# Summing the experts' results in DRAM with accumulating scatters instead of writing one row per choice and adding the rows later

## The chip, the cores and the metric

The kernel runs on one core of a Trainium2 chip. A core has five engines that work at the same time and wait for each other by semaphores: TensorE (PE: matmuls and transposes; its weight loads are listed as PEld), VectorE (DVE), ScalarE (ACT), GpSimd (POOL) and SyncE (SP, which here only issues transfers). Sixteen DMA engines move data between DRAM and SBUF. SP and ACT issue plain transfers; GpSimd issues the scatters, in which each of 128 rows goes to a DRAM row of its own that is named by an index in SBUF. The metric is the device time of one execution in microseconds (us); lower is better. The time of the kernel before is the median of 3 runs.

## The reference

The input x is 32 x 64 tokens of 256 floats (2048 tokens). Two layers follow; each is an attention block and a mixture of experts, both added to x. All arithmetic is float32.

```python
x = x + _L0_xattn_ref(_layernorm(x), ctx_2048, ctx_2048, W_q, W_k, W_v, W_o)   # 8 heads over the feature axis
x = x + _L0_ffn_ref(_layernorm(x), ...)    # 16 experts, 2 per token, and one shared expert
x = x + _L1_xattn_ref(_layernorm(x), ctx_2048, mask_BxS2_bk0)                  # one head, masked
x = x + _L1_ffn_ref(_layernorm(x), ...)    # 32 experts, 6 per token, and one shared expert
```

In the first mixture each token's result is the sum of its 2 chosen experts, each weighted by its probability; in the second it is the sum of 6 of 32, weighted by normalised sigmoid scores:

```python
probs = jax.nn.softmax(xt @ gate_w.T, axis=-1)
topw, topi = jax.lax.top_k(probs, K)                       # K = 2, E = 16
h = jax.nn.silu(xt @ W1.T + B1) * (xt @ W3.T + B3)         # for every expert
acc = acc + wcol[:, None] * (h @ W2.T + B2)
...
combine = jnp.sum(jax.nn.one_hot(topk_i, N_EXP) * topk_w[..., None], axis=1)   # 6 of 32
routed = jnp.einsum('tef,efd,te->td', jax.nn.silu(g) * u, wd, combine)
```

## The kernel before

The 2048 tokens are NT = 16 tiles of 128 tokens, one token a partition. The program is six phases in a row: `setup`, `attend_heads`, `experts` for layer 0, `attend_masked`, `experts` for layer 1 and `finish`. Between two phases all engines meet at a barrier. The running x stays in SBUF for the whole program (`m.x`, reached by `token_rows`).

Each phase gives every engine its own instruction stream in program order, written as a software pipeline (`pipeline`): `step` is called for each tile, and one step handles several tiles in different stages (`tile_of(u, j, -3)` is the tile three steps back). `pipeline(eng, step, tiles, unroll, lead, lag)` starts `lead` steps early and ends `lag` steps late; the middle is a hardware loop. An engine waits only at its own `wait_ge`, and everything behind that wait on the same engine waits too.

**attend_heads and attend_masked.** Each step normalises a tile, attends, normalises again and routes: it picks each token's experts and sends one copy of the token's row per choice (256 values, a destination and a weight) into its expert's list in DRAM, by a scatter on GpSimd (`router_pool_send`, L630: 2 sends a tile in layer 0, 6 in layer 1). It also computes the shared expert, whose result `shared_dve_add` (L800) adds to the tile in SBUF four steps after the tile's attention began. SP loads tokens, context and the experts' weights (`load_experts`) ahead of use. In `attend_heads` the last thing that SP issues is the load of the experts' biases (`bias_in`, 2816 KB, L1143); TensorE waits for it, with the weights, at the start of `experts`.

**experts.** The lists are worked through in tiles of 128 rows, 48 tiles in layer 0 and 128 in layer 1. For a tile SP loads 128 list rows (L1176), TensorE transposes them and computes gate and up, then down; ScalarE or VectorE scales the result by the weight into `y`, a ring of RING = 8 buffers. GpSimd then sends `y` by a scatter into `results` (L1350). `results` has one row for each token and choice, so no row is written twice. Rows that only fill up a tile have a destination beyond the end, and the bounds check of the scatter leaves them out. In the first 16 or 32 tiles SP also writes a tile of such rows behind the end of every list (L1186). The ring is also what lets GpSimd fall behind: a buffer of `y` is written again 8 tiles later, after its scatter has landed (`s_out[k]`).

**The sums.** In `attend_masked` SP loads the two result rows of each token (256 KB a tile, L1395), and VectorE adds them to x one after the other (L1561, L1565). `finish` does the same with the six rows of layer 1: a load of 768 KB a tile (L1696) into one of two buffers, four additions on VectorE (L1710 to L1716), and the store of the finished tile by ScalarE's queue (L1724). A buffer is loaded again when the first addition of the tile two back is done (`wait_reuse(sp, s_a, t, 2)`).

## Time and profile before

| | |
|---|---|
| median of 3 runs (824.38, 824.54, 1111.44) | 824.54 us |
| the profiled execution, its span from the first to the last instruction | 830.0 us |
| PE busy | 624.5 us, 75% |
| DVE busy | 453.6 us, 55% |
| ACT busy | 347.0 us, 42% |
| POOL busy | 345.4 us, 42% |
| moved by DMA | 114.31 MB, mean 138 GB/s |

The profile is one execution on the chip. Its own time is known by its span; the 5.46 us by which the span is above the median are 0.7%, and every duration below belongs to that execution. Busy times of engines overlap. A share of busy time over the whole span says little here, since the six phases have different limits: each has to be read by itself. An engine that is idle in a phase that another engine bounds costs nothing.

### The profile page before, as it was taken

The page shows a single profiled execution, that of the slowest core. Times are in us where ns is not written, and L with a number is a line of the kernel's source. Part 1 is how long each engine was busy: PE and PEld are TensorE (multiplying, and loading weights), DVE is VectorE, ACT ScalarE, POOL GpSimd, SP SyncE. Part 2 cuts the span into 40 slices and gives each one's busy share as a digit, 9 for nine tenths or more (in the row PEclk, how much of TensorE's full clock was granted, in tenths as well). Part 3 has the DMA queues.
Part 4 walks back from the last instruction along what each step waited for, and adds up shares of the span by engine and source line. Part 5 has one row for each costly group of instructions (what it writes and reads, how often), then busy time and mean ns, then how long its engine had stood idle before and what let it go on. Part 6 is the DMA issues. An engine that isn't in the chain of part 4 may idle for free. (4 is left out here: it accounts for less than half of the span.)

```text
span 830.0 us, 18448 instructions
## 1 busy us (share of the span) xinstructions
PE 624.5 (75%) x3914; PEld 515.9 (62%) x3915; DVE 453.6 (55%) x1943; ACT 347.0 (42%) x1012; POOL 345.4 (42%) x385
## 2 busy tenths in 40 slices
PE   2799999988489999924877778648798988988000
PEld 1578888867367677713766667537687877877000
DVE  2576666663244444434777775315455655556365
ACT  2677777752044444415555554113343433433000
POOL 4133333330013333320777777505555656656000
PEclk9999999995589999965787885659999999999555
DMA  6533333500063322126666762237755554343596
GB/s 169 156 105 102 100 101 97 195 29 14 17 175 123 102 83 59 50 75 189 202 207 218 227 201 88 89 102 212 231 162 159 166 148 137 94 109 97 214 289 219
DMA packets 81675, 114.31 MB, mean 138 GB/s; under 512 B 16413, under 2 KB 67420, under 8 KB 81506
## 3 DMA queue, kind: packets, MB, share of 16 engines
q1 hardware_dynamic: 64450, 77.75, 33.1%
q0 software_dynamic: 14592, 33.73, 11.0%
q10 hardware_dynamic: 2592, 2.36, 0.8%
q8 instruction: 15, 0.25, 0.1%
q14 instruction: 26, 0.21, 0.1%
HBM read 71.39 MB, written 48.68 MB: 145 GB/s over the span
## 5 line engine op out<-in xcount | busy, mean ns | idle before, releaser
L1350 POOL DMA_INDIRECT results<-moe_y,moe_result_places x176 | 172.6, 980 | 211.7 <-ACT moe_y L1273 96.4
L630 POOL DMA_INDIRECT lists<-route_rows,route_slot x128 | 126.6, 989 | 121.3 <-DVE route_slot L557 60.0
L1217 PE MATMUL bank<-w_in,moe_rowsT 128*128 x704 | 175.3, 373 | 0.0
L1231 PE MATMUL banks<-w_out,moe_hiddenT 96*128 (+1 forms) x448 | 126.1, 381 | 0.0
L1217 PEld LDWEIGHTS bank<-w_in,moe_rowsT 128*128 128x128 f32 x704 | 115.9, 195 | 12.9 <-issue 1.1
L1257 ACT ACTIVATE moe_rowsT<-bank 128x256 f32<-128x256 f32 x176 | 67.2, 382 | 130.7 <-PE bank L1210 130.6
L1312 DVE COPY moe_hiddenT<-bank 96x128 f32<-96x128 f32 (+1 forms) x176 | 56.5, 321 | 90.6 <-PE bank L1224 90.6
L737 PE MATMUL banks<-route_hT,sw_in 128*96 128x128 f32 (+1 forms) x640 | 95.3, 315 | 12.4 <-DVE x_all L800 12.4
L1210 PE MATMUL bank<-ident,moe_rows 128*128 128x128 f32 x352 | 70.7, 283 | 42.9 <-issue 24.9
L737 PEld LDWEIGHTS banks<-route_hT,sw_in 128*96 128x96 f32 (+1 forms) x640 | 88.6, 206 | 15.7 <-issue 15.7
L1210 PEld LDWEIGHTS bank<-ident,moe_rows 128*128 128x128 f32 x352 | 48.6, 145 | 69.2 <-issue 34.3
L1231 PEld LDWEIGHTS banks<-w_out,moe_hiddenT 96*128 96x128 f32 (+1 forms) x448 | 71.6, 191 | 7.8 <-issue 0.2
L1295 DVE TENSOR_TENSOR moe_gate_up<-bank,bias_in 128x352 f32<-128x352 f32 x48 | 25.2, 525 | 69.8 <-PE bank L1217 69.8
L1318 DVE TENSOR_SCALAR moe_y<-banks,moe_rows 128x256 f32<-128x256 f32 x128 | 61.5, 481 | 0.6 <-PE banks L1231 0.6
L791 PE MATMUL banks<-sw_out,shared_hidden 128*128 128x128 f32 (+1 forms) x320 | 58.5, 332 | 3.2 <-DVE shared_hidden L776 3.2
L1224 PE MATMUL bank<-ident,moe_hidden 128*96 128x128 f32 (+1 forms) x224 | 53.7, 275 | 0.6 <-DVE moe_hidden L1301 0.6
L791 PEld LDWEIGHTS banks<-sw_out,shared_hidden 128*128 128x128 f32 (+1 forms) x320 | 48.5, 229 | 8.1 <-DVE shared_hidden L776 3.6
L363 POOL TENSOR_TENSOR norm_rstd<-norm_var_eps,mhalf 128x2 f32<-128x2 f32 x37 | 26.6, 720 | 54.0 <-DVE norm_var_eps L352 53.4
L1267 ACT ACTIVATE moe_silu<-bank 128x96 f32<-128x96 f32 x128 | 32.2, 251 | 37.9 <-PE bank L1217 37.9
L619 ACT ACTIVATE route_rows<-norm_input 128x512 f32<-128x512 f32 (+1 forms) x32 | 33.6, 1051 | 29.3 <-DMA lists<-route_rows,route_slot 29.3
L1267 ACT ACTIVATE moe_silu<-moe_gate_up 128x176 f32<-128x176 f32 x48 | 16.8, 350 | 66.0 <-DVE moe_gate_up L1295 66.0
L1301 DVE TENSOR_TENSOR moe_hidden<-bank,moe_silu 128x96 f32<-128x96 f32 x128 | 31.8, 249 | 14.3 <-ACT moe_silu L1267 13.6
(176 smaller groups left out, 1006.2 us busy)
## 6 DMA issues: line engine op xcount, KB each, us to landing
moe_rows<-lists SPq DMA_DIRECT2D x176, 129.0 KB, 2.1
finish_results<-results SPq DMA_DIRECT2D x16, 768.0 KB, 5.1
lists<-zrow SPq DMA_DIRECT2D x48, 129.0 KB, 3.4
w_in<-in_wgu SPq DMA_DIRECT2D x16, 384.0 KB
w_in<-in_w SPq DMA_DIRECT2D x16, 352.0 KB
masked_results<-results SPq DMA_DIRECT2D x16, 256.0 KB, 2.7
w_out<-in_wd SPq DMA_DIRECT2D x16, 192.0 KB
w_out<-in_w SPq DMA_DIRECT2D x16, 176.0 KB
```

Of the source, the lines that this page charges most:

```text
L630: pool.indirect_dma_start(m.lists[r.l.n][:, :], bass.IndirectOffsetOnAxis(ap=r.slot[:, b, k:k + 1], axis=0), r.pay[:, b, k, :], None).then ...
L737: last = nc.tensor.matmul(bank[0:fs, c * P:(c + 1) * P], m.sw_in[s.l.n][:, d, half * s.l.fs + f0:half * s.l.fs + f0 + fs], r.hT[:, b, d, : ...
L791: last = nc.tensor.matmul(s.out[:, half, :], s.hid[0:fs, b, c, :], m.sw_out[l.n][0:fs, c, cols], start=(c == 0 and not l.bias), stop=(c == ...
L1210: last = nc.tensor.transpose(xT_ps[k % 2][:, c * P:(c + 1) * P], rows[:, k, c * P:(c + 1) * P], m.ident[:, :])
L1217: last = mm(gu_ps[k % 2][:, 0:2 * f], xT[:, k % 2, c, :], m.w_in[:, c, bass.ds(e * (2 * f), 2 * f)], start=(c == 0), stop=(c == DC - 1))
L1224: last = nc.tensor.transpose(hT_ps[k % 2][0:fc, c * P:(c + 1) * P], hid[:, k % 2, c * fc:(c + 1) * fc], m.ident[:, :])
L1231: last = mm(y_ps[k % 2][:, 0:D], hT[:, k % 2, c, :], w_out[:, c, bass.ds(e * D, D)], start=(c == 0), stop=(c == kc - 1))
L1257: nc.scalar.activation(xT[:, k % 2, :, :], xT_ps[k % 2][:, 0:D].rearrange("p (c n) -> p c n", c=DC), ACT.Copy).then_inc(s_xT, 1)
L1267: nc.scalar.activation(sil[:, k % 2, :], src, ACT.Silu).then_inc(s_sil, 1)
L1312: v.tensor_copy(hT[:, k % 2, :, :], hT_ps[k % 2][0:fc, 0:kc * P].rearrange("p (c n) -> p c n", c=kc)).then_inc(s_hT, 1)
L1318: v.tensor_scalar(y[:, k, :], y_ps[k % 2][:, 0:D], rows[:, k, WEIGHT:ROW], None, ALU.mult).then_inc(s_y, 1)
L1350: pool.indirect_dma_start(m.res[l.n][:, :], bass.IndirectOffsetOnAxis(ap=dest[:, k, :].bitcast(U32), axis=0), y[:, k, :], None, bounds_che ...
```

## The change

Each token gets one row in each of several sum arrays in DRAM: 2 arrays in layer 0 and 4 in layer 1, each of 2048 rows and 128 more that nobody reads. The scatter of a finished expert tile adds into an array (`compute_op=ALU.add`) instead of writing. Tile t goes to array t mod 2 or t mod 4, and GpSimd waits before a send until the send to the same array before it has landed, since two tiles can hold the same token. There is no bounds check any more: rows that only fill up a tile are added to the 128 spare rows. Array 0 starts as x itself: when a tile's shared expert is added, SP stores the tile there (`store_sum`). The other arrays start as zeros, which SP writes during `attend_heads` (`zero_sums`), four stores of 128 KB a tile. The later phases load the arrays (2 or 4 loads of 128 KB a tile) and add them; `finish` has four buffers instead of two and two additions a tile instead of four.

```diff
+        self.sums = 2 if n == 0 else 4
...
+def zero_sums(eng, m, t):
+
+    for l in LAYERS:
+        for i in range(1, l.sums):
+            eng.dma_start(m.sums[l.n][i][bass.ds(t * P, P), :], m.zeros[:, 0:D]).then_inc(m.sem_zero_sums, 16)
+
+
+def zero_sums_count():
+    return 16 * NT * sum(l.sums - 1 for l in LAYERS)
+
+
+def store_sum(eng, m, l, t, s_stored):
+    eng.dma_start(m.sums[l.n][0][bass.ds(t * P, P), :], token_rows(m, t)).then_inc(s_stored, 16)
+
...
                         load_experts(sp, m, a, l, t)
-
-                pipeline(sp, step, NT, 2, 2, 0)
+                        zero_sums(sp, m, t)
+                    t5, _b, _u = tile_of(u, j, -5)
+                    if exists(t5, NT):
+                        sp.wait_ge(sh.s_x, t5 + 1)
+                        store_sum(sp, m, l, t5, s_stored)
+
+                pipeline(sp, step, NT, 2, 2, 6)
                 sp.dma_start(m.bias_in[:, :], a["b13"].rearrange("(o n) -> o n", o=1).to_broadcast([P, 16 * 352])).then_inc(s_bias, 16)
+                sp.wait_ge(s_stored, 16 * NT)
...
                     pool.wait_ge(s_y, t + 1)
                     pool.wait_ge(s_dest, t + 1)
+                    before, at, turn = tile_of(u, j, -l.sums, RING)
+                    if not isinstance(t, int) or before >= 0:
+                        pool.wait_ge(s_out[at], (turn + 1) * 16)
                     hold(pool, m)
-                    pool.indirect_dma_start(m.res[l.n][:, :], bass.IndirectOffsetOnAxis(ap=dest[:, k, :].bitcast(U32), axis=0),
-                                            y[:, k, :], None, bounds_check=l.out_rows - 1, oob_is_err=False).then_inc(s_out[k], 16)
-
+                    pool.indirect_dma_start(m.sums[l.n][k % l.sums][:, :], bass.IndirectOffsetOnAxis(ap=dest[:, k, :].bitcast(U32), axis=0),
+                                            y[:, k, :], None, compute_op=ALU.add).then_inc(s_out[k], 16)
+
+                pool.wait_ge(m.sem_zero_sums, zero_sums_count())
                 pipeline(pool, send, n, RING, 0, 0)
...
                     wait_reuse(sp, s_sum, t, 2)
-                    sp.dma_start(res[:, b, :], m.res[0][bass.ds(t * (P * l0.top), P * l0.top), :].rearrange("(p k) d -> p (k d)", k=l0.top)).then_inc(s_res[b], 16)
+                    for i in range(l0.sums):
+                        sp.dma_start(res[:, b, i * D:(i + 1) * D], m.sums[0][i][bass.ds(t * P, P), :]).then_inc(s_res[b], 16)
...
-                def add_first(t, b, u):
-                    dve.wait_ge(s_res[b], u * 16 + 16)
-                    v.tensor_tensor(token_rows(m, t), token_rows(m, t), res[:, b, 0:D], ALU.add).then_inc(s_add, 1)
-
-                def add_second(t, b):
-                    dve.wait_ge(s_add, t + 1)
-                    v.tensor_tensor(token_rows(m, t), token_rows(m, t), res[:, b, D:2 * D], ALU.add).then_inc(s_sum, 1)
+                def add_sums(t, b, u):
+                    dve.wait_ge(s_res[b], u * 32 + 32)
+                    v.tensor_tensor(token_rows(m, t), res[:, b, 0:D], res[:, b, D:2 * D], ALU.add).then_inc(s_sum, 1)
...
-                    wait_reuse(sp, s_a, t, 2)
-                    sp.dma_start(res[:, b, :], m.res[1][bass.ds(t * (P * l.top), P * l.top), :].rearrange("(p k) d -> p (k d)", k=l.top)).then_inc(s_res[b], 16)
-
-                pipeline(sp, load, NT, 2, 0, 0)
+                    t, b, _u = tile_of(u, j, 0, FR)
+                    wait_reuse(sp, s_d, t, FR)
+                    for i in range(l.sums):
+                        sp.dma_start(res[:, b, i, :], m.sums[1][i][bass.ds(t * P, P), :]).then_inc(s_res[b], 16)
+
+                pipeline(sp, load, NT, FR, 0, 0)
...
+                    v.tensor_tensor(res[:, b, 0:2, :], res[:, b, 0:2, :], res[:, b, 2:4, :], ALU.add).then_inc(s_a, 1)
                     dve.wait_ge(s_a, t + 1)
...
+                    v.tensor_tensor(token_rows(m, t), res[:, b, 0, :], res[:, b, 1, :], ALU.add).then_inc(s_d, 1)
```

Not shown: `attend_masked` gets the same `store_sum` at the end of SP's step and the same lag of 6; FR = 4 is the number of buffers in `finish`; `setup` makes the tile of zeros on VectorE and gives every choice the token's own number as its destination, and every fill-up row 2048 and more.

On SP, at the end of `attend_heads`, the stream before ends with the last weights and the load of the biases (each row is a transfer, written as destination, source and shape):

```order
L1128 DMA context<-in_ctx 128x256
L218 DMA w_in<-in_w13 128x2x352
L220 DMA w_out<-in_w2 88x2x256
L1143 DMA bias_in<-in_b13 128x5632
L840 UNCONDITIONAL_BRANCH
```

and now with four stores of zeros and the stores of the last seven tiles in front of the biases:

```order
L1149 DMA context<-in_ctx 128x256
L220 DMA w_in<-in_w13 128x2x352
L222 DMA w_out<-in_w2 88x2x256
L229 DMA sums0_1<-zeros 128x256
L229 DMA sums1_1<-zeros 128x256
L229 DMA sums1_2<-zeros 128x256
L229 DMA sums1_3<-zeros 128x256
L237 DMA sums0_0<-x_all 128x256 x7
L1169 DMA bias_in<-in_b13 128x5632
L861 UNCONDITIONAL_BRANCH
```

Each of the seven stores waits for its tile's shared expert, so the load of the biases now stands behind the last addition of the phase.

On GpSimd, in the loop of `experts` for layer 0, two sends and what stands around them before (semaphores are printed under the name that their slot had first: `route0_w4` is here `s_y`, `route0_w2` is `s_dest`):

```order
L1350 DMA results0<-moe0_y,moe0_result_places 4096x256 [waits route0_w2,route0_w4] x8
L98 UNCONDITIONAL_BRANCH
L98 ISA
L1350 DMA results0<-moe0_y,moe0_result_places 4096x256 [waits route0_w2,route0_w4]
L1347 REGISTER_ALU
```

and now:

```order
L98 UNCONDITIONAL_BRANCH
L98 ISA
L1378 REGISTER_ALU [waits route0_w4,route0_w2]
L1380 DMA sums0_0<-moe0_y,moe0_result_places 2176x256 [waits route0_negm]
L1374 REGISTER_ALU
L1380 DMA sums0_1<-moe0_y,moe0_result_places 2176x256 [waits route0_idx,route0_w2,route0_w4]
L1374 REGISTER_ALU
L1378 ISA [waits route0_w4,route0_w2]
L1380 DMA sums0_0<-moe0_y,moe0_result_places 2176x256 [waits norm0_normed_h]
```

Each send has a third wait (here `route0_negm`, `route0_idx` and `norm0_normed_h`: the landing of the send two tiles back), and the sends alternate between `sums0_0` and `sums0_1`.

On SP, the first loads of `finish` and the head of its loop, before:

```order
L1689 UNCONDITIONAL_BRANCH [waits barrier_Pool_Activation_PE_DVE_SP_release]
L1696 DMA finish_results<-results1 128x1536 x2
L98 UNCONDITIONAL_BRANCH
L98 ISA
L1696 ISA [waits constants_made]
L1696 DMA finish_results<-results1 128x1536
```

and now, from the fourth tile's loads on:

```order
L1727 DMA finish_results<-sums1_0 128x256
L1727 DMA finish_results<-sums1_1 128x256
L1727 DMA finish_results<-sums1_2 128x256
L1727 DMA finish_results<-sums1_3 128x256
L98 UNCONDITIONAL_BRANCH
L98 ISA
L1727 ISA [waits norm0_rstd_done]
L1727 DMA finish_results<-sums1_0 128x256
L1727 DMA finish_results<-sums1_1 128x256
```

Where one transfer of 128 x 1536 floats stood there are four of 128 x 256, and four tiles are under way instead of two. The wait ahead of a loop's load is the release of its buffer: `constants_made` is printed for `s_a`, `norm0_rstd_done` for `s_d`.

## Rows read from the trace of the kernel before

**Rows 1.** Busy time by stretch: start:end, length, each engine, clock, DMA share, GB/s.

```profile
40.00:166.00 126.00, 123.37 (x1054) 105.25 (x1052) 87.49 (x408) 95.44 (x301) 41.28 (x48) 1.00 0.38 116
...
400.00:480.00 80.00, 61.76 (x424) 53.54 (x423) 59.04 (x319) 44.56 (x121) 61.00 (x65) 0.82 0.70 219
...
560.00:615.00 55.00, 46.85 (x279) 40.37 (x278) 29.06 (x124) 19.52 (x62) 31.33 (x32) 0.97 0.72 209
615.00:752.00 137.00, 124.01 (x767) 108.06 (x766) 79.95 (x340) 54.01 (x170) 80.25 (x83) 1.00 0.46 135
...
774.00:830.00 56.00, 0.00 (x0) 0.00 (x0) 34.15 (x64) 0.00 (x0) 0.00 (x0) 0.50 0.79 262
```

**Rows 2.** The chain that ended last, in `finish`: start, us, what.

```profile
774.36 4.15 DMA finish_results<-results
...
779.52 0.42 DVE x_all L1712
...
792.94 0.97 DVE finish_sums L1710
...
827.25 0.43 DVE x_all L1716
```

**Rows 3.** DMA queues: packets, MB, share (q1 SP, q0 GpSimd, q10 ACT).

```profile
q1 hardware_dynamic: 64450, 77.75, 33.1%
q0 software_dynamic: 14592, 33.73, 11.0%
q10 hardware_dynamic: 2592, 2.36, 0.8%
```

**Rows 4.** Order of time, 128 KB context load and TensorE's use of it.

```profile
17.68 0.43 SPq L1128 DMA_DIRECT2D context<-in_ctx  x1
...
23.33 0.42 PE L852 MATMUL bank<-w_attention,norm_queries 128*128 128x128 f32 x1
```

**Rows 5.** Transfers by issue: count, KB each, us to landing.

```profile
moe_rows<-lists SPq DMA_DIRECT2D x176, 129.0 KB, 2.1
```

**Rows 6.** The same load of `context` at 17.7 us: issue to landing.

```profile
DMA to landing us min/median/max: 4.1/4.1/4.1
```

**Rows 7.** Busy time while `bias_in` is moved.

```profile
150.00:154.00 4.00, 3.99 (x35) 3.57 (x34) 2.60 (x8) 2.70 (x9) 1.27 (x2) 1.00 0.99 422
```

**Rows 8.** Order of time, end of `attend_heads`, start of layer 0's experts.

```profile
218.99 0.42 DVE L800 TENSOR_TENSOR x_all<-banks,x_all 128x256 f32<-128x256 f32 x1 [4.76 <-PE banks L791]
...
226.76 0.35 SPq L1176 DMA_DIRECT2D moe_rows<-lists  x1
...
228.98 0.69 PE L1210 MATMUL bank<-ident,moe_rows 128*128 128x128 f32 x2 [6.07 <-DMA moe_rows<-lists]
```

**Rows 9.** Order of time, GpSimd's sends, layer 0's experts.

```profile
239.58 1.00 POOL L1350 DMA_INDIRECT results<-moe_y,moe_result_places  x1 [29.79 <-ACT moe_y L1273]
242.05 0.99 POOL L1350 DMA_INDIRECT results<-moe_y,moe_result_places  x1 [1.48 <-ACT moe_y L1273]
...
359.19 0.98 POOL L1350 DMA_INDIRECT results<-moe_y,moe_result_places  x1 [0.30 <-issue]
```

**Rows 10.** Order of time, GpSimd's sends, layer 1's experts.

```profile
560.36 1.00 POOL L1350 DMA_INDIRECT results<-moe_y,moe_result_places  x1 [24.16 <-DVE moe_result_places L1307]
...
751.04 0.98 POOL L1350 DMA_INDIRECT results<-moe_y,moe_result_places  x1 [2.90 <-DVE moe_y L1318]
...
767.83 0.98 POOL L1350 DMA_INDIRECT results<-moe_y,moe_result_places  x1 [0.30 <-issue]
769.11 0.98 POOL L1350 DMA_INDIRECT results<-moe_y,moe_result_places  x1 [0.30 <-DMA results<-moe_y,moe_result_places]
```

**Rows 11.** Landing of the scatters into `results`, 238 to 360 us.

```profile
DMA to landing us min/median/max: 2.1/2.4/3.9
```

**Rows 12.** The same, 580 to 615 us.

```profile
DMA to landing us min/median/max: 2.4/3.9/4.9
```

**Rows 13.** Order of time, GpSimd's sends into the lists, `attend_masked`.

```profile
431.58 0.98 POOL L630 DMA_INDIRECT lists<-route_rows,route_slot  x1 [0.30 <-issue]
```

More of the change, by code:

```diff
@@ L175, in program @@
         m.lists = [nc.dram_tensor(f"lists{l.n}", (l.list_rows, ROW), F32, kind="Internal").ap() for l in LAYERS]
-        m.res = [nc.dram_tensor(f"results{l.n}", (l.out_rows, D), F32, kind="Internal").ap() for l in LAYERS]
+        m.sums = [[nc.dram_tensor(f"sums{l.n}_{i}", (TOKENS + P, D), F32, kind="Internal").ap() for i in range(l.sums)] for l in LAYERS]
         m.sem_weights = [sem("loaded_moe0"), sem("loaded_moe1")]
@@ L181, in program @@
         m.sem_zero_lists = sem("zero_lists")
+        m.sem_zero_sums = sem("zero_sums")
+        m.zeros = sb("zeros", [P, 2 * D])
         setup(nc, m, a)
@@ L298, in _ @@
                 v.memset(m.w_att[:, :, :], 0.0).then_inc(s_zero, 1)
+                v.memset(m.zeros[:, :], 0.0).then_inc(s_zeros, 1)
                 for l in LAYERS:
@@ L835, in attend_heads @@
         s_y, s_x1 = sem("y_ps"), sem("x1_done")
+        s_stored = sem("tokens_stored")
         BH = P // HC
@@ L1383, in attend_masked @@
         s_res = [sem("results_even"), sem("results_odd")]
-        s_add, s_sum = sem("first_added"), sem("all_added")
+        s_sum = sem("all_added")
+        s_stored = sem("tokens_stored")
         s_qT, s_qT_sb, s_kT_sb, s_sc, s_sm, s_filled, s_max, s_exp = (
@@ L1415, in step @@
                         load_experts(sp, m, a, l, t1)
-                pipeline(sp, step, NT, 2, 2, 0)
+                    t5, _b, _u = tile_of(u, j, -5)
+                    if exists(t5, NT):
+                        sp.wait_ge(sh.s_x, t5 + 1)
+                        store_sum(sp, m, l, t5, s_stored)
+                pipeline(sp, step, NT, 2, 2, 6)
+                sp.wait_ge(s_stored, 16 * NT)
             @block.tensor
@@ L1680, in sem @@
             return m.phase.take("finish_" + name)
-        res = ctx.enter_context(nc.sbuf_tensor("finish_results", [P, 2, l.top * D], F32))
-        part = ctx.enter_context(nc.sbuf_tensor("finish_sums", [P, 2, 3 * D], F32))
-        s_res = [sem("results_even"), sem("results_odd")]
-        s_a, s_b, s_c, s_d = sem("six_to_three"), sem("three_to_two"), sem("two_to_one"), sem("summed")
+        FR = 4
+        res = ctx.enter_context(nc.sbuf_tensor("finish_results", [P, FR, l.sums, D], F32))
+        s_res = [sem(f"results{i}") for i in range(FR)]
+        s_a, s_d = sem("four_to_two"), sem("summed")
         s_out = sem("stored")
@@ L1704, in step @@
                 def step(u, j):
[L1705 to L1718 removed]
+                    t, b, r = tile_of(u, j, 0, FR)
+                    dve.wait_ge(s_res[b], r * (16 * l.sums) + 16 * l.sums)
+                    v.tensor_tensor(res[:, b, 0:2, :], res[:, b, 0:2, :], res[:, b, 2:4, :], ALU.add).then_inc(s_a, 1)
+                    dve.wait_ge(s_a, t + 1)
+                    v.tensor_tensor(token_rows(m, t), res[:, b, 0, :], res[:, b, 1, :], ALU.add).then_inc(s_d, 1)
+                pipeline(dve, step, NT, FR, 0, 0)
             @block.scalar
```

28 lines of the change are left out of this document (6 added, 22 removed).

## The prediction

> **What bounds the kernel now.** The stages have different limits, so I read first the busy time by stretch [rows 1], to see which engine is full in which stage. `attend_heads` is TensorE's: 123.37 of 126 us. In `attend_masked` (400 to 480) no engine is full by its busy time, but GpSimd is with the gap after each send (worked out below). Layer 1's experts are near TensorE, 124.01 of 137 us, and GpSimd has 80.25 us in 83 sends. In `finish` the three compute engines PE, ACT and POOL do nothing, the DMA engines are busy for 0.79 and DVE for 34 of 56 us. Then I read the chain that ended last [rows 2]: it alternates between a load of 768 KB and the first addition, 0.97 us, from 774.36 to the last addition's end at 827.68. So `finish` takes 53.3 us and is one load after another; that is the place where fewer bytes are worth time. Elsewhere the change adds transfers and waits, and the question is what hides them.
>
> The sum is made against the profiled span of 830.0 us. The median of the runs is 824.54, so 5.46 us lower; I take the differences over to the median as they are.
>
> **finish: loads and additions.** Before, 768 KB a tile in 6 KB runs. Now 4 loads of 128 KB in 1 KB rows, with four tiles under way. VectorE does one addition of 128 x 512 and one of 128 x 256. The second costs 0.42 us, and the first lies between 0.42 and the 0.97 of 128 x 768, so about 0.7; with two waits 1.2 us a tile, 19 us in all. Two things can set the pace. (1) The DMA engines: a tile is 512 loaded rows and 128 stored ones, 640/16 = 40 packets an engine. Packets of about 1 KB cost between 41 ns (q10: 0.8% of 830 us on 16 engines over 2592 packets) and 68 ns (q1, 33.1% over 64450, mean 1.2 KB) [rows 3]. That is 1.64 to 2.72 us a tile, 26 to 43.5 us for 16. (2) SP's issue: a back-to-back transfer occupies SP for about 0.43 us [rows 4], with the step to the next about 0.5: 4 x 0.5 = 2.0 us a tile, 32 us. The two are close, I take 2.2 us a tile, 35 us, nearer to the packets in the middle of (1) and above (2). To that come the landing of the last load, 2.1 us [rows 5], and 1.2 us of additions: 38.3 us against 53.3, so **-15 us**. With 32 us of issue it is -18, with 43.5 us of packets -6.5. What is late next here is SP or the DMA engines, not VectorE.
>
> The Trainium skill (DMA: Bandwidth & Descriptors, Rules for kernel authors) speaks against this edit: it wants 1 MiB or more in a transfer and says that under 64 KB one pays mostly overhead, and here 768 KB become four of 128 KB. The trace disagrees as far as it goes, since loads of 129 KB land after 2.1 us while the next are already issued [rows 5].
>
> **attend_heads: zeros and stores.** 64 stores of zeros (512 KB a tile) and 16 of x. In the steady part the DMA engines are at 0.38 [rows 1]; 640 rows add 40 packets x 46 ns = 1.84 us an engine to a step of 10.5 us (GpSimd's 48 operations there are four a step), so 0.38 becomes 0.55, and TensorE stays the bound. Without that cover it would be 16 x 1.84 = 29 us. Each `store_sum` waits on SP for a tile's shared addition, and behind it on SP stand the next step's loads; these are used two steps later, so nothing is late. At the start it is tighter. The context of tile 1 is issued at 17.68, lands 4.1 us later, at 21.8, and TensorE uses it at 23.33 [rows 4, 6], a slack of 1.5 us. Ahead of it now stand four stores of zeros: 4 x 0.47 = 1.9 us of issue, or 32 packets x 46 ns = 1.5 us of data, which partly overlap. It is late by 0 to 3.4 - 1.5 = 1.9 us; I take **+0.5**.
>
> **bias_in behind the last store.** Before, the load was issued while tiles were still being worked on; now it is issued after the last shared addition, which ends at 219.41 [rows 8]. 128 x 22.5 KB = 2.88 MB at 422 GB/s, the rate while it was moved [rows 7], take 6.8 us, with issue and landing about 9.3: it lands near 229. TensorE's first transpose of layer 0's experts starts at 228.98, for rows issued at 226.76 [rows 8]. These rows now queue behind the biases. Bounds: 0, if the load is through by 227, and at two thirds of that rate another 3.4; I take **+0.7**.
>
> **The sends: a third wait and an addition.** Before, a send is 0.98 us of GpSimd, and 1.28 back to back with the gap of 0.30. In layer 0 the sends go from 239.58 to 359.19, 47 steps of 2.545 us [rows 9]; in layer 1 from 560.36 to 769.11, 127 steps of 1.644 us [rows 10]. The new wait binds when an accumulating scatter takes longer from issue to landing than two steps of layer 0 (5.1 us) or four of layer 1 (6.6 us). Behind the wait stand the next sends, and after 8 tiles whoever refills `y`. The trace shows no accumulating scatter. From below its landing is that of a plain one, 2.4 us [rows 11]; from above I add a whole load from DRAM ahead of the write, 2.1 us less 0.34 of issue: 4.2 us. I take 3.2, because the eight rows of an engine need not wait for each other. In the first 32 tiles of layer 1 plain ones take 3.9, at most 4.9 [rows 12], so up to 5.7 to 6.6 us against 6.6: just enough. So the wait costs **0** in both. Where a last scatter ends a stage, its longer landing shows: twice 0.8 (0 to 1.8 each), **+1.6**.
>
> What passes through the DMA engines: a plain scatter is 11.0% of 830 us over 304 scatters [rows 3], 0.30 us of every engine. With the read of the target 0.6, at most 0.9. In layer 1's first 32 tiles 0.72 of 1.68 us are taken already [rows 1], 1.21 us; 1.51 fits, 1.81 doesn't, and costs 32 x 0.13 = 4 us. After that 0.46 of 1.65 leaves room. The Trainium skill (Collectives: The Full Stack, The bandwidth ceiling: the fold count and why AG ≠ RS ≠ AR) says that an addition in a DMA engine needs two source reads on one ring and runs at about half the rate of a copy; no row here shows one, and by it the scatter would be 0.6 us and the sum the same.
>
> GpSimd's own time for the send is the price that the trace shows least. The lists' sends without a bounds check take 0.98 like these [rows 13], so dropping the check brings nothing. I take 0.98 again, with 0.05 more for the third wait (bounds 0.98 and double, as for two sends): from 751.04 on the 15 last sends are back to back [rows 10], so **+1**. Before that layer 1 has 1.64 us a tile for 1.28, and layer 0 more.
>
> **attend_masked.** VectorE has one addition of 0.42 us less a tile, SP one more load and one store. A step is six sends and one small operation of GpSimd: 65 operations in 80 us [rows 1] make 8.6 us a step, and six times 0.98 with a gap of 0.30 [rows 13] are 7.7 of them, the small operation most of the rest. So GpSimd is full and covers the gain and the loss: **0**. If it were not, 16 x 0.42 = 7 us could come back.
>
> **Sum:** -15 + 0.5 + 0.7 + 1.6 + 1 = -11.2. 830.0 becomes 818.8, and the median 824.54 becomes **813.3**. The bounds of these terms give 824.54 - 18 = 806.5, and on the other side -6.5 + 1.9 + 3.4 + 3.6 + 4 + 1 = +7.4, so 832.
>
> **Rivals.**
> (A) Slower: GpSimd needs longer for an accumulating send, since it has to describe a read of the target as well as a write. Place: layer 1's experts. It decides from 1.34 us (1.64 less the gap of 0.30); each tenth beyond costs 128 x 0.1 = 12.8 us, so from 1.43 us the gain is gone. At 1.6 us it costs 34 us (847), at double, 1.96, 80 us (893). For it: the work may grow with the number of descriptors. Against it: a row of 258 floats with no check and one of 256 with a check cost the same 0.98, so much of it looks fixed.
> (B) Landing: if the rows of a scatter are added one after another and it lands after 6 us instead of 3.2, layer 0 steps at 3.05 instead of 2.545: 47 x 0.5 = +24 us, and about 837; at 7 us 860. Against it: 2.4 us for a plain one, of which 0.3 is data.
> (C) `finish` doesn't gain: its loads of 1 KB rows move at the pace of before, 3.3 us a tile. Then -15 falls away and the time is 828. For it: DMA is at 0.79 already [rows 1]; against it: a third fewer bytes to load. The rule on transfer sizes in the Trainium skill (DMA: Bandwidth & Descriptors, Rules for kernel authors) points this way.
> (D) More gain: `finish` at -18 and a start, a bias load and stage ends that are hidden altogether: 806 or a little less.
>
> **How the numbers follow.** Forecast with its bounds 0.60, A 0.15, B 0.10, C 0.08, D 0.07. A measurement of this kernel tells about 2% from no change, 16.5 us: 808.0 and 841.0. Faster than 808 are D and the lower end of the forecast: 0.12. Slower than 841 are the most of A and half of B, with something for costs that I don't see: 0.23. Within 2%: 0.65. The range reaches from 806 to 850: it holds the forecast, C, half of B and a third of A.
>
> **What would show it.** In `finish` 35 to 40 us from first load to last addition, and the chain through SP's issue or a load, not through the additions. In layer 1's experts sends at about 1.0 us and 1.64 us a tile; in layer 0 2.5 us. Scatters landing after about 3.2 us. TensorE's first transpose in layer 0 within 1 to 2 us of its old distance from the last shared addition. I am wrong if GpSimd is busy for more than 1.4 us a send, if GpSimd's idle time before a send is put down to an earlier scatter's landing, or if `finish` still takes 50 us.

## The result and the profile after

The kernel after takes **848.79 us** (median of four runs, 845.60 to 853.95) against 827.89 us for the kernel before, measured beside it: a ratio of 1.027, with a 95% interval of 1.023 to 1.032. The forecast was 813.3 us, within 2%; the kernel became slower by more than that. (The run of 1111.44 us counts in the median of before, but not in the ratio.)

The profiled execution of after is the lowest of its four, 845.60 us with a span of 843.8 us, and that of before, with a span of 830.0, lies above its median; the spans differ by 13.8 us, the medians by 20.9. The two traces, cut at events that both have, put the 13.8 us here (differences before rounding):

| stretch | before, us | after, us | forecast | measured |
|---|---|---|---|---|
| start to the last shared addition of `attend_heads` | 219.0 | 218.1 | +0.5 | -0.9 |
| to TensorE's first transpose of layer 0's experts | 10.0 | 13.3 | +0.7 | +3.3 |
| to the first send | 10.6 | 10.5 | 0 | -0.1 |
| layer 0, first to last send | 119.6 | 121.0 | 0 | +1.4 |
| to the first load of the masked phase | 7.4 | 8.8 | +0.8 | +1.5 |
| to the last shared addition of the masked phase | 170.5 | 165.4 | 0 | -5.1 |
| to TensorE's first transpose of layer 1's experts | 13.6 | 14.1 | 0 | +0.5 |
| to the first send | 9.7 | 9.3 | 0 | -0.4 |
| **layer 1, first to last send** | **208.8** | **236.7** | **+1** | **+28.0** |
| to the first load of `finish` | 5.2 | 6.6 | +0.8 | +1.4 |
| `finish` | 53.3 | 37.5 | -15 | -15.8 |

One line outweighs all that `finish` won. The busy time by stretch of the kernel after, which answers to [rows 1] (columns as there; the stretch of `finish` has moved):

```profile
40.00:166.00 126.00, 123.20 (x1051) 105.05 (x1049) 87.19 (x404) 95.29 (x299) 41.23 (x48) 1.00 0.50 150
240.00:360.00 120.00, 116.64 (x551) 84.26 (x549) 57.78 (x186) 50.30 (x138) 71.46 (x46) 1.00 0.63 103
560.00:615.00 55.00, 45.84 (x283) 39.55 (x282) 29.11 (x125) 19.80 (x63) 45.16 (x29) 1.00 1.02 201
615.00:752.00 137.00, 118.19 (x686) 97.22 (x685) 78.25 (x305) 48.43 (x153) 114.73 (x74) 1.00 0.88 143
804.00:842.00 38.00, 0.00 (x0) 0.00 (x0) 17.87 (x32) 0.00 (x0) 0.00 (x0) 0.50 0.88 273
```

In 615 to 752 GpSimd went from 80.25 us in 83 sends to 114.73 us in 74: 0.97 to 1.55 us for one, and 74 tiles instead of 83 in the same time. The rest of these 137 us is the gap of 0.30 after each send: 74 x 1.85 = 137. GpSimd is full, and TensorE fell from 124.01 to 118.19. The sends in order of time in layer 0 and layer 1, which answer to [rows 9, 10]:

```profile
241.89 1.60 POOL L1380 DMA_INDIRECT sums<-moe_y,moe_result_places  x1 [33.59 <-ACT moe_y L1300]
...
362.93 1.55 POOL L1380 DMA_INDIRECT sums<-moe_y,moe_result_places  x1 [0.52 <-issue]
560.49 1.61 POOL L1380 DMA_INDIRECT sums<-moe_y,moe_result_places  x1 [23.59 <-DVE moe_y L1345]
...
693.06 1.56 POOL L1380 DMA_INDIRECT sums<-moe_y,moe_result_places  x1 [0.30 <-issue]
694.92 1.55 POOL L1380 DMA_INDIRECT sums<-moe_y,moe_result_places  x1 [0.30 <-issue]
...
797.21 1.55 POOL L1380 DMA_INDIRECT sums<-moe_y,moe_result_places  x1 [0.30 <-issue]
```

The idle time in brackets tells which wait counts: it is 0.30 ahead of nearly every send of layer 1, the gap that every send has, so no wait for an earlier scatter shows there. 236.72 us over 127 steps are 1.864 us each. Layer 0 has the same 1.55 us but 2.55 us a tile for it, and loses 1.4 us.

The DMA queues, which answer to [rows 3]: q0 has 31488 packets instead of 14592 and takes 28.7% instead of 11.0%.

```profile
q1 hardware_dynamic: 87490, 86.15, 35.6%
q0 software_dynamic: 31488, 40.00, 28.7%
```

The end of `attend_heads` in order of time, which answers to [rows 8]: the biases are issued right behind the last shared addition, the first list rows 6.5 us later, and TensorE starts 13.3 us after that addition instead of 10.0. What it waits for is shown in experiment 6.

```profile
218.06 0.42 DVE L820 TENSOR_TENSOR x_all<-banks,x_all 128x256 f32<-128x256 f32 x1 [4.73 <-PE banks L811]
...
218.90 0.43 SPq L1169 DMA_DIRECT2D bias_in<-in_b  x1
225.38 0.35 SPq L1203 DMA_DIRECT2D moe_rows<-lists  x1
...
231.38 1.09 PE L1237 MATMUL bank<-ident,moe_rows 128*128 128x128 f32 x4 [9.40 <-issue]
```

The chain that ended last, in `finish`, which answers to [rows 2]. It runs through SP's issue of the loads and reaches a load and the additions only at the last tile:

```profile
803.84 0.34 SPq L1727
804.22 0.43 SPq L1727
...
836.33 0.38 SPq L1727
836.81 3.29 DMA finish_results<-sums
840.12 0.70 DVE finish_results L1738
840.96 0.42 DVE x_all L1740
```

### The profile page after: what moved, and what is told of

Its sections match the earlier page's. It is cut to its first block and busy times, and to the rows that moved or that the text cites. A ratio compares the mean times of both kernels' runs of the same rounds, so it can differ in the third digit from the quotient of the medians.

```text
span 843.8 us, 18531 instructions
## 1 busy us (share of the span) xinstructions
PE 625.2 (74%) x3914; PEld 507.5 (60%) x3915; DVE 443.2 (53%) x1896; ACT 346.8 (41%) x1012; POOL 446.0 (53%) x385
## 3 DMA queue, kind: packets, MB, share of 16 engines
q0 software_dynamic: 31488, 40.00, 28.7%
## 5 line engine op out<-in xcount | busy, mean ns | idle before, releaser
L1380 POOL DMA_INDIRECT sums<-moe_y,moe_result_places x176 | 273.6, 1555 | 144.5 <-ACT moe_y L1300 58.6
L1258 PE MATMUL banks<-w_out,moe_hiddenT 96*128 (+1 forms) x448 | 128.8, 387 | 0.0
L1244 PEld LDWEIGHTS bank<-w_in,moe_rowsT 128*128 128x128 f32 x704 | 115.4, 194 | 13.8 <-issue 2.0
L757 PE MATMUL banks<-route_hT,sw_in 128*96 128x128 f32 (+1 forms) x640 | 92.3, 308 | 12.4 <-DVE x_all L820 12.4
L757 PEld LDWEIGHTS banks<-route_hT,sw_in 128*96 128x96 f32 (+1 forms) x640 | 85.5, 200 | 15.6 <-issue 15.6
L811 PE MATMUL banks<-sw_out,shared_hidden 128*128 128x128 f32 (+1 forms) x320 | 55.3, 319 | 3.2 <-DVE shared_hidden L796 3.2
L811 PEld LDWEIGHTS banks<-sw_out,shared_hidden 128*128 128x128 f32 (+1 forms) x320 | 45.7, 217 | 7.8 <-DVE shared_hidden L796 3.6
L1251 PEld LDWEIGHTS bank<-ident,moe_hidden 128*96 128x96 f32 (+1 forms) x224 | 27.8, 125 | 30.8 <-DVE moe_hidden L1328 17.4
```

Of the source, the lines that this page charges most:

```text
L757: last = nc.tensor.matmul(bank[0:fs, c * P:(c + 1) * P], m.sw_in[s.l.n][:, d, half * s.l.fs + f0:half * s.l.fs + f0 + fs], r.hT[:, b, d, : ...
L811: last = nc.tensor.matmul(s.out[:, half, :], s.hid[0:fs, b, c, :], m.sw_out[l.n][0:fs, c, cols], start=(c == 0 and not l.bias), stop=(c == ...
L1244: last = mm(gu_ps[k % 2][:, 0:2 * f], xT[:, k % 2, c, :], m.w_in[:, c, bass.ds(e * (2 * f), 2 * f)], start=(c == 0), stop=(c == DC - 1))
L1251: last = nc.tensor.transpose(hT_ps[k % 2][0:fc, c * P:(c + 1) * P], hid[:, k % 2, c * fc:(c + 1) * fc], m.ident[:, :])
L1258: last = mm(y_ps[k % 2][:, 0:D], hT[:, k % 2, c, :], w_out[:, c, bass.ds(e * D, D)], start=(c == 0), stop=(c == kc - 1))
L1380: pool.indirect_dma_start(m.sums[l.n][k % l.sums][:, :], bass.IndirectOffsetOnAxis(ap=dest[:, k, :].bitcast(U32), axis=0), y[:, k, :], Non ...
```

## The experiments

Theory T says that the addition makes GpSimd's own work for a send longer, and that this work sets the pace of layer 1's experts. Its rivals are the form of the send, a full queue, and the wait for the earlier scatter.

**1. The addition alone taken out.**

```diff
-   y[:, k, :], None, compute_op=ALU.add).then_inc(s_out[k], 16)
+   y[:, k, :], None).then_inc(s_out[k], 16)
```

> The kernel after with its sends into the sum arrays as plain writes: the addition alone is left out, so the output holds one expert's result for each array instead of the sum. Arrays, zeros, stores, third wait, missing bounds check and finish stay. Theory T (the addition makes GpSimd's own work for a send longer, 0.98 to 1.555 us, and the longer send bounds layer 1's experts): the send is 0.98 us again, layer 1's sends take about 209 us from first to last instead of 236.7, and the kernel takes 848.8 - 28 = about 821 us, 0.99 of the kernel before. Rival F (the form of the send apart from the addition does it: no bounds check, a third wait, fill-up rows that are written now): the send stays at 1.55 us and the time at 849 us. Rival W (the wait for the earlier scatter paces the stage): the time falls as with T, but because landings are shorter, and idle time ahead of sends in the kernel after would have been put down to landings; the send itself stays at 1.55 us.

Measured: 815.00 us, ratio to before 0.986 (0.976 to 0.995). The first send of layer 1, one in the middle and the last, in order of time:

```profile
560.24 0.96 POOL L1380 DMA_INDIRECT sums<-moe_y,moe_result_places  x1 [23.09 <-DVE moe_y L1345]
...
694.25 0.96 POOL L1380 DMA_INDIRECT sums<-moe_y,moe_result_places  x1 [0.30 <-DVE moe_result_places L1334]
...
766.68 0.96 POOL L1380 DMA_INDIRECT sums<-moe_y,moe_result_places  x1 [0.30 <-DMA sums<-moe_y,moe_result_places]
```

206.4 us instead of 236.7, and 33.8 us less in all. The third wait, the missing check and the fill-up rows are still in this kernel, so F falls. W asks for a send that stays at 1.55 us, so it falls for this kernel too; experiment 5 comes back to it. q0 has 14592 packets again.

**2. Every fourth send with the addition.**

```diff
-   y[:, k, :], None, compute_op=ALU.add).then_inc(s_out[k], 16)
+   y[:, k, :], None, **(dict(compute_op=ALU.add) if k % 4 == 0 else {})).then_inc(s_out[k], 16)
```

> The kernel after, in which only tiles 0, 4, 8, ... are sent with the addition and the other three of four as plain writes (most of the summing is left out). Theory T: the duration goes by the kind of the send, 1.555 us with the addition and 0.98 us without, although both go through the same queue; a mean tile of layer 1 is (1.555 + 3 x 0.98) / 4 + 0.30 = 1.42 us of GpSimd, below the 1.644 us of before, so layer 1 takes about 209 us and the kernel about 821 us. Rival Q (a send is long because the queue or the DMA engines behind it are full, by three times as many packets as before): with a quarter of the additions the queue is no longer full, so both kinds are alike, near 0.98 us.

Measured: 818.65 us (one run), layer 1 in 209.1 us. Four sends in a row:

```profile
692.69 0.96 POOL L1380 DMA_INDIRECT sums<-moe_y,moe_result_places  x1 [0.31 <-issue]
695.71 1.61 POOL L1380 DMA_INDIRECT sums<-moe_y,moe_result_places  x1 [2.05 <-DVE moe_y L1345]
697.62 0.98 POOL L1380 DMA_INDIRECT sums<-moe_y,moe_result_places  x1 [0.30 <-DVE moe_y L1345]
698.90 0.96 POOL L1380 DMA_INDIRECT sums<-moe_y,moe_result_places  x1 [0.30 <-issue]
```

The send with the addition is long even after GpSimd has waited 2.05 us for `y`, and those right behind it are short. A queue that is full would not know which is which. Q falls.

**3. The bounds check back.**

```diff
-   y[:, k, :], None, compute_op=ALU.add).then_inc(s_out[k], 16)
+   y[:, k, :], None, bounds_check=TOKENS - 1, oob_is_err=False, compute_op=ALU.add).then_inc(s_out[k], 16)
```

> The kernel after with the bounds check back in the accumulating send, so that rows that only fill up a tile are not added to the spare rows (4096 of 16384 rows of layer 1's sends, 2048 of 6144 of layer 0's). Nothing of the result is left out. Theory T with a cost for every row of the send, moved or not: the send stays at 1.55 us and layer 1 at 237 us; the DMA share of its middle falls from 0.88 towards 0.75, and the time stays within 0.5% of 849 us. Rival P (only rows that are moved cost GpSimd time): a quarter fewer rows in layer 1 take a quarter of the 0.58 us that were added, 1.41 us a send, so layer 1 takes about 219 us and the kernel about 831 us. Rival Q (a full queue): fewer packets shorten the send in the same way, and more in layer 0, where a third of the rows goes, than in layer 1.

Measured: 849.81 us, ratio 1.027 (1.017 to 1.037), the send 1.55 us, layer 1 236.1 us. The middle of layer 1:

```profile
615.00:752.00 137.00, 119.70 (x685) 98.42 (x684) 77.50 (x303) 48.14 (x152) 114.73 (x74) 0.99 0.76 127
```

The DMA share falls from 0.88 to 0.76, as forecast, and GpSimd's 74 sends take the same 114.73 us. A row that isn't moved costs GpSimd what a moved one costs, so P falls, and the DMA engines are not what paces the stage.

**4. Sends of half the rows.**

```diff
-   bass.IndirectOffsetOnAxis(ap=dest[:, k, :].bitcast(U32), axis=0), y[:, k, :], None, compute_op=ALU.add)
+   bass.IndirectOffsetOnAxis(ap=dest[0:64, k, :].bitcast(U32), axis=0), y[0:64, k, :], None, **(dict(compute_op=ALU.add) if l.n else {}))
```

> The kernel after with sends of the first 64 rows of a tile alone, as plain writes in layer 0 and with the addition in layer 1 (half of the results and layer 0's sums are left out). Whole sends are 0.96 us plain and 1.555 us with the addition; the DMA queue has 48 and 144 packets for them (14592 and 31488 packets in all). Theory N (the time goes by the packets that GpSimd describes, 0.006 us each on top of about 0.67 us): 32 packets plain and 80 with the addition, so 0.87 and 1.16 us; layer 1 is then 1.46 us of GpSimd a tile, below the 1.644 of before, and takes about 209 us. Rival M (the addition costs a fixed amount for a send, whatever its size): 1.555 less what a plain send saves by half its rows, so 1.4 to 1.55 us, and layer 1 stays above 220 us.

Measured: 834.63 us (one run), layer 1 in 218.6 us. A plain send of layer 0 and two with the addition in layer 1:

```profile
250.70 0.90 POOL L1380 DMA_INDIRECT sums<-moe_y,moe_result_places  x1 [1.62 <-DMA sums<-moe_y,moe_result_places]
...
652.07 1.41 POOL L1380 DMA_INDIRECT sums<-moe_y,moe_result_places  x1 [0.30 <-DVE moe_y L1345]
653.78 1.41 POOL L1380 DMA_INDIRECT sums<-moe_y,moe_result_places  x1 [0.30 <-DMA sums<-moe_y,moe_result_places]
```

N, which I had thought the better one, falls: the packets came out as it says (17920 in all), the durations did not. 64 rows less save 0.06 us plain and 0.14 us with the addition. By a straight line through the two sizes, which is an estimate, a send costs 0.84 us and 0.0009 a row plain, 1.27 us and 0.0022 a row with the addition: of the 0.59 us that the addition adds to a whole send 0.43 would be the same for any size. What GpSimd does in that time no run shows. The kernel is also a third point for T. GpSimd's time a tile with the gap, times 127, is 1.26 x 127 = 160 us in experiment 1, 1.43 x 127 = 181 in experiment 2, 1.71 x 127 = 217 here and 1.86 x 127 = 236 after. The stage took 206.4, 209.1, 218.6 and 236.7: something else near 207 us until GpSimd is longer, then GpSimd.

**5. Two arrays instead of four in layer 1.**

```diff
-        self.sums = 2 if n == 0 else 4
+        self.sums = 2
...
-                    v.tensor_tensor(res[:, b, 0:2, :], res[:, b, 0:2, :], res[:, b, 2:4, :], ALU.add).then_inc(s_a, 1)
-                    dve.wait_ge(s_a, t + 1)
```

> The kernel after with two sum arrays in layer 1 instead of four; nothing of the result is left out. A send now waits for the send two tiles back. Theory T (GpSimd's own time for the send paces layer 1): two sends take 2 x 1.86 = 3.72 us, and an accumulating scatter lands 2.4 to 2.8 us after its issue over most of the stage, so the stage stays at 237 us, except in its first 32 tiles, where landings of up to 4.4 us can cost at most 16 x 0.7 = 11 us. Finish loads half as much: a tile is 256 loaded and 128 stored rows, 24 packets an engine or two issues of SP of 0.5 us, 1.0 to 1.6 us, so about 24 us instead of 37.5. In all 849 - 13 + (0 to 11) = 836 to 847 us. Rival W (the waits for earlier scatters pace the stage): every pair of tiles waits for a landing, idle time before sends is put down to an earlier scatter all through the stage, and it takes well over 250 us.

Measured: 901.12 us, ratio 1.088 (1.082 to 1.094). `finish` went to 22.0 us, as forecast, but layer 1 to 307.8 us, which is W's outcome. Four sends in order of time:

```profile
690.34 1.55 POOL L1380 DMA_INDIRECT sums<-moe_y,moe_result_places  x1 [0.59 <-DVE moe_result_places L1334]
692.84 1.55 POOL L1380 DMA_INDIRECT sums<-moe_y,moe_result_places  x1 [0.95 <-DVE moe_result_places L1334]
695.02 1.55 POOL L1380 DMA_INDIRECT sums<-moe_y,moe_result_places  x1 [0.62 <-DVE moe_result_places L1334]
697.49 1.55 POOL L1380 DMA_INDIRECT sums<-moe_y,moe_result_places  x1 [0.92 <-DVE moe_result_places L1334]
```

And the scatters issued from 650 to 750 us, in the view of transfers by issue (count, us to landing):

```profile
sums<-moe_y,moe_result_places POOLq DMA_INDIRECT x43, 3.8
```

So with two arrays the wait for the earlier scatter paces the stage at about 2.4 us a tile, and with four (4 x 1.86 = 7.4 us from a send to the next into its array, and 0.30 us of idle time ahead of nearly every send) it doesn't. Neither theory held for every number of arrays; T holds for the four of this change.

**6. The biases ahead of the last stores.**

```diff
+                        if isinstance(t, int) and t == NT - 1:
+                            sp.dma_start(m.bias_in[:, :], ...).then_inc(s_bias, 16)
...
                 pipeline(sp, step, NT, 2, 2, 6)
-                sp.dma_start(m.bias_in[:, :], ...).then_inc(s_bias, 16)
```

> The kernel after with one step undone: the load of the experts' biases is issued behind the last experts' weights and zeros, ahead of the last seven stores of x, as it was placed before. Theory: the rows of layer 0's experts no longer queue behind the biases, and the distance from the last shared addition of attend_heads to TensorE's first transpose of layer 0's experts goes from 13.3 back to about 10 to 10.5 us; 3 us less in all, so 846 us. Rival: the distance stays at 13 us because the first rows come late for another reason (the last store of x, which must land before the phase ends), and nothing is gained; or the biases now collide with loads of the last tiles, and attend_heads ends later by as much.

Measured: 847.13 us, ratio 1.021 (1.010 to 1.031), which overlaps that of the kernel after. The same rows as above:

```profile
224.27 0.42 DVE L820 TENSOR_TENSOR x_all<-banks,x_all 128x256 f32<-128x256 f32 x1 [4.76 <-PE banks L811]
...
231.59 0.35 SPq L1204 DMA_DIRECT2D moe_rows<-lists  x1
...
233.68 0.69 PE L1238 MATMUL bank<-ident,moe_rows 128*128 128x128 f32 x2 [5.49 <-DMA moe_rows<-lists]
```

The distance is 9.4 us instead of 13.3, so the late biases cost 3.9 us there. They are not a wait for rows queued behind them, as the expectation has it. By the semaphores of the trace after, the biases landed at 228.01 and the first rows at 228.37, 3.0 us before the transpose. TensorE waits at the start of `experts` for the biases themselves, and only behind that wait does its sequencer read the table that names the expert of each tile, here before and after (duration in ns; first and last start):

```profile
L108 PEldq TENSOR_LOAD <-tab x1: 2825/2825/2825, 224.9 to 224.9; - x1
L108 PEldq TENSOR_LOAD <-tab x1: 3289/3289/3289, 228.0 to 228.0; - x1
```

In the kernel before, and in this experiment (from 230.20, 2.87 us), the read runs while the first rows are on their way, and the rows end the wait; in the kernel after it starts with the landing of the biases, and 3.29 us later TensorE starts.

In this execution `attend_heads` itself ended 6.2 us later. That is no collision with the biases: they were issued at 148.15, and the tiles up to 170 us keep their steps of 10.5 us. The step that is longer lies where the granted clock falls, here in 178 to 184 us (0.50) and in the kernel after only behind 190 (1.00 in the same stretch). In total the gain can't be told from this scatter.

**7. More buffers in `finish` of the kernel before.**

```diff
-        res = ctx.enter_context(nc.sbuf_tensor("finish_results", [P, 2, l.top * D], F32))
+        res = ctx.enter_context(nc.sbuf_tensor("finish_results", [P, 4, l.top * D], F32))
...
-                    wait_reuse(sp, s_a, t, 2)
+                    wait_reuse(sp, s_a, t, 4)
```

> The kernel before with four buffers instead of two in finish, nothing else. It tells what of the 15.8 us that finish won comes from loads that are further ahead, and what from fewer bytes. Theory B (bytes): finish moves 12 MB in and 2 MB out at 262 GB/s now, with the DMA engines at 0.79; four buffers bring them towards 1.0, 332 GB/s, so 53.3 becomes about 44 us, and the kernel 816 us, 0.989 of before. Rival S (a load is held up by its own 6 KB runs or by the additions, not by the two buffers): finish stays at 53 us and the time within 0.3% of before. Rival L (latency alone: with enough loads ahead bytes don't matter): finish goes to 38 us as in the kernel after, and the time to 810 us.

Measured: **811.38 us, ratio 0.981 (0.975 to 0.987)**: faster than both kernels. `finish` takes 39.7 us. Its busy time, which answers to the last of [rows 1]:

```profile
767.00:807.00 40.00, 0.00 (x0) 0.00 (x0) 33.05 (x64) 0.00 (x0) 0.00 (x0) 0.50 0.91 364
```

364 GB/s instead of 262: the DMA engines no longer run dry between loads. S falls. The time is nearer to L than to B, but neither names what sets the pace now. The chain that ended last is VectorE's, tile after tile; its last tile:

```profile
804.50 0.96 DVE finish_sums L1710
805.59 0.42 DVE x_all L1712
806.01 0.34 DVE finish_sums L1713
806.38 0.43 DVE x_all L1716
```

The first rows are there 4.2 us after the first load is issued, and from then on the four additions of 16 tiles fill the 35.5 us to the end, 2.2 us a tile. So with four buffers VectorE bounds this `finish`, and the 364 GB/s are what it takes in, not what the DMA engines can move.

**8. Fewer buffers in `finish` of the kernel after.**

```diff
-        FR = 4
+        FR = 2
```

> The kernel after with two buffers instead of four in finish; nothing of the result is left out. With before (two buffers, 53.3 us), before with four buffers (39.7 us) and after (four buffers, 37.5 us) it completes the four cases. Theory D (the depth won it, since with two buffers a load waits for the additions of the tile two back and the DMA engines run dry meanwhile): finish goes to 45 to 53 us and the kernel to about 860 us. Rival B (fewer bytes won it): finish stays at 37 to 40 us.

Measured: 860.61 us (one run), `finish` 48.8 us. Its chain, a load of 3.0 us, two additions and SP's four issues in turn, every two tiles:

```profile
845.67 0.41 SPq L1727
846.18 3.05 DMA finish_results<-sums
849.25 0.70 DVE finish_results L1738
850.08 0.43 DVE x_all L1740
850.69 0.33 SPq L1727
```

With 53.3, 39.7, 48.8 and 37.5 us the four cases are complete. Two more buffers win 13.6 us with six rows a token and 11.3 with four; a third fewer bytes and half the additions win 4.5 us with two buffers and 2.2 with four. So `finish` gained by the buffers, which do not need the sums. The 2.2 us are no price of the bytes: at four buffers VectorE's four additions set the pace before and SP's issue of four loads after.

**9. Sums in layer 0 alone.** Layer 0, the masked phase and the early biases from the kernels above, layer 1 as before, four buffers in `finish` as in experiment 7:

```diff
+                    if l.n == 0:
+                        pool.indirect_dma_start(m.sums[l.n][k % l.sums][:, :], ..., compute_op=ALU.add).then_inc(s_out[k], 16)
+                    else:
+                        pool.indirect_dma_start(m.res[1][:, :], ..., bounds_check=l.out_rows - 1, oob_is_err=False).then_inc(s_out[k], 16)
```

> A mixture: layer 0 as in the kernel after (two sum arrays, accumulating sends, one addition a tile in the masked phase), layer 1 as before (one row for each choice, plain sends with a bounds check), four buffers in finish, and the biases loaded ahead of the last stores. Nothing of the result is left out. Theory T: layer 1's sends are 0.98 us again and the stage takes 209 us; layer 0 keeps its 121 us, since 1.86 us a send fits into its 2.55 us a tile; the masked phase keeps the 5 us that it won; the start has one store of zeros a tile instead of four; finish is 44 us. In all 825.4 + 1.4 - 5 - 9 = about 813 us, 0.985 of before. Rival: the masked phase's 5 us came from stores or loads that moved, not from the addition, or finish gains nothing; then 817 to 826 us.

Measured: 818.92 us, ratio 0.988 (0.982 to 0.993). Layer 1 took 206.6 us, layer 0 121.0, `finish` 39.6, as expected of them. But it is 7.5 us longer than experiment 7: the sums of layer 0 bring nothing, although GpSimd has room for them there. In the two profiled executions the masked phase (165.1 us against 167.1) gives little back, and the sends of layer 0 (121.0 against 119.4) and the landing of their last scatter cost 1.6 and 1.4 us. The largest part, 5.6 us, lies in `attend_heads`, which ended at 224.9 us instead of 219.3; whether its stores cause that stays open.

**10. A second addition in the masked phase.**

```diff
+                def add_again(t, b):
+                    dve.wait_ge(s_add, t + 1)
+                    v.tensor_tensor(res[:, b, 0:D], res[:, b, 0:D], res[:, b, D:2 * D], ALU.add).then_inc(s_sum, 1)
```

> The kernel after with a second addition of 128 x 256 on VectorE in each step of the masked phase, at the place where the kernel before had its second one; its result goes into a buffer that nobody reads, so nothing of the output is left out. Over the runs so far, the time from the first load of sums to the last shared addition is 164.1 to 168.3 us (mean 165.8 of eight) with one addition, and 170.5 and 167.1 us in the two with two. Theory V (VectorE's additions are on the path of that phase): 169 to 171 us. Rival G (GpSimd's six sends a tile set its pace, and the difference is scatter between executions): 164 to 168 us, as in the others.

Measured: 852.31 us (one run). From the first load to the last shared addition:

```profile
378.73 1.76 SPq L1428 DMA_DIRECT2D masked_results<-sums  x4
...
543.00 0.42 DVE L820 TENSOR_TENSOR x_all<-banks,x_all 128x256 f32<-128x256 f32 x1 [1.25 <-PE banks L811]
```

164.3 us with the second addition in it, as short as any without. In this run VectorE's additions are not on that path, and V falls.

## Why the prediction was wrong, step by step

- **The step that failed is "GpSimd's own time for the send ... I take 0.98 again".** I called it the price that the trace shows least, gave it bounds of 0.98 and double, and put only +1 into the sum and its upper end. It is 1.555 us, above the 1.4 us that the prediction itself named as the sign of being wrong, and layer 1's sends took 28.0 us more. Rival A named the place, the point from which it decides (1.34 us) and, for 1.6 us, 847 us; by its price 1.555 us make 128 x 0.215 = 27.5 us. It got 0.15. The bounds of the forecast's own terms end at 832; the range up to 850 holds the measured time only because it was drawn to take in part of the rivals. The row that I held against it, two plain sends alike with and without a check [rows 13], speaks of checks and of row lengths. It said nothing of the addition. Experiment 3 shows that the check changes nothing in a send with the addition (1.55 us either way), and experiment 1 that the addition does. A's reason, that GpSimd has to describe a read of the target too, is not shown: by experiment 4 most of the longer time does not go with the rows, and its cause inside GpSimd stays open.
- **finish -15: measured -15.8, for another reason in part.** The size and the chain through SP's issue came as forecast: the 64 loads were issued in 33.0 us, against 32. But the prediction put the gain down to fewer bytes and did not price the four buffers apart; experiments 7 and 8 give 11 to 14 us to the buffers and 2 to 5 to the rest. At like DMA shares (0.91 and 0.88) 364 GB/s were moved with loads of 768 KB and 273 with loads of 128 KB. The Trainium skill (DMA: Bandwidth & Descriptors, Rules for kernel authors) wants large transfers. The trace agrees, but the rows became shorter too, 1 KB instead of 6, and no run takes the two apart. What the four small loads a tile cost `finish` here is SP's time to issue them, which set its pace.
- **bias_in +0.7: measured +3.3**, and 3.9 by experiment 6, at and beyond the upper bound of 3.4. The load itself came as forecast, landing 9.1 us after its issue against 9.3. The wait was wrong: the prediction let rows queue behind the biases, but the rows were there in time. TensorE waits for the biases, and behind that wait stands its read of the table of experts, 3.29 us, a term that the sum does not have.
- **Stage ends +1.6: measured 2.9**, 1.5 and 1.4. With plain writes (experiment 1) both ends are back at 7.5 and 5.4 us, so it is the longer landing of the addition.
- **The landing, 3.2 us: 3.8 us** in the steady part (experiment 5), inside the bounds; but the next send into the array starts another 0.8 to 0.9 us later, which the sum left out. The new wait cost nothing in layer 1 with four arrays and next to nothing in layer 0, so B didn't happen; with two arrays in layer 1 the wait does bind.
- **A scatter on the DMA engines, "0.6, at most 0.9" us of each engine: about 1.12.** From experiment 1 to after, q0 rises from 13.1% of 812.4 us to 28.7% of 843.8, 136 us over 176 sends, 0.77 each on top of the plain 0.35 (13.1% of 812.4 us over 304 sends). That is about three times a plain write. The Trainium skill (Collectives: The Full Stack, The bandwidth ceiling: the fold count and why AG ≠ RS ≠ AR) has a collective that adds at about half the rate of one that copies, a factor of two; the measured three decides here. In layer 1's first 32 tiles the DMA share is 1.02, so the engines are full there too; GpSimd's 1.86 us a tile hid it.
- **attend_masked 0: -5.1 between the two profiles.** Over twelve traces the phase takes 164.1 to 170.5 us, and 167.1 in experiment 7 with its code unchanged, so most of this is scatter; the two additions don't pace it (experiment 10).
- **Start +0.5: not seen.** `attend_heads` ends at 218.1 us after and 219.0 before. It ended between 217.6 and 224.9 in the ten executions with stores of sums among the experiments and after it, and at 219.0 and 219.3 in the two without; whether the stores bring the fall of the clock forward was not settled.

## What to carry to other kernels

Before a scatter is made to add, price GpSimd's work for one send and not only the bytes: with the gap after it, it has to fit into the time that a tile has there. When a change edits a stage in two ways, as here rows and buffers, price each alone; the part that wins may not need the rest. When a wait moves, look at what stands behind it on the same engine, as the read of the table did here. An upper bound that a text itself calls uncertain belongs in the sum of the worst case, at its price beyond the stage's spare time.

## What the runs showed of the hardware that I had not expected

- A send with the addition costs GpSimd 1.555 us against 0.96 to 0.98 plain, for 128 rows of 1 KB; 1.41 against 0.90 for 64. By these two sizes most of the difference doesn't depend on the rows.
- It makes 144 packets on its queue instead of 48: (31488 - 14592) / 176 = 96 more for each of 176 sends.
- It lands 3.8 us after its start instead of 2.4 to 2.6. With the 0.8 to 0.9 us from a landing to the send that waited for it, one array took a send every 4.65 us in experiment 5.
- Rows that a bounds check leaves out cost GpSimd as much as others (1.55 us a send either way); they spare only the DMA engines (0.76 against 0.88).
- TensorE's sequencer took 2.83 us before, 2.87 in experiment 6 and 3.29 after to read the table of experts; where that read stands behind a wait, it comes on top of the wait.
